# Unread 128x512 products on TensorE through an attention stage, and its output bias added by GpSimd

### Which function is being tuned?

```python
h = concatenate([patch_tokens(x), txt], axis=1)          # (32, 81, 128)
h = h + attention(layernorm(h))
h = h + experts(layernorm(h))                            # 64 experts, 4 per token

def attention(x):
    q, k, v = heads(split(x @ W_qkv + b_qkv))            # 8 heads of 16
    dots = einsum('bhid,bhjd->bhij', q, k) * 16 ** -0.5
    attn = softmax(dots * mask)
    out_attn = merge(einsum('bhij,bhjd->bhid', attn, v)) @ W_out + b_out
    # h_t = p * x_t + q * h_(t-1), summed over 16 states with weights gamma
    x_cema = moving_average(x, p_coeff, q_coeff, gamma)
    w = softmax(adaptive_weights)
    return w[0] * out_attn + w[1] * x_cema
```

### Which lines change?

A zero bf16 tile `beat` (128x512) is made by VectorE, and `keep_pace(out, times)` multiplies its first 128 columns with all 512, into a PSUM bank whose content is overwritten before it is read: 12 times before the first transposes, 8 times before the first chunk of the averages, 4 times before each chunk from the third on, and 3 times before the transposes of every image but the first. These products wait for what their place waits for and feed nothing. The product that added the bias row in `project_out` (a row of ones times `bias[0:1]`) is gone; in its place VectorE multiplies `bias` once by the attention's weight `mix[:, 0:1]`, and GpSimd adds it to all of `r` in 8 instructions of four images, after all 32 images are normalised; the first `add_cema` waits for these.

```diff
@@ -687,7 +687,7 @@
         r = r_home[0:N, :, :]
         ident = sb("ident_c", [PART, PART])
         bias = sb("bias", [N, D])
-        ones_row = sb("ones_row", [1, N])
+        beat = sb("beat", [PART, 512], BF16)
         mask = sb("mask", [N, N])
         pair_of = sb("pair_of", [D, 2])
         head_of = sb("head_of", [D, PAIRS, 2])
@@ -781,7 +781,7 @@
         B2 = ps_g[0:ROWS, 0, 0:COLS * D]
         ps_facts = [ps_s[:, 0, :], ps_s[:, 1, :], ps_p[:, 0, :]]
 
-        names = """setup_pool half_ok h_in h_rest bv_done bias_ok ones_ok st_ok m_gap m_ok var_ok rstd_ok shift_ok
+        names = """setup_pool half_ok h_in h_rest bv_done bias_ok bias_w r_base beat_ok ones_ok st_ok m_gap m_ok var_ok rstd_ok shift_ok
             xn_ok xn_rest hankel_in0 hankel_in1 toeplitz_ok cema_done cema_added
             x_turned xT_ok k_done k_ok q_done q_ok v_done v_ok vx_one
             s_first0 s_first1 s_done s_masked s_max p_part p_ok p_turned pT_ok o_done o_inv o_ok o_turned oT_ok w_done r_ok
@@ -1076,6 +1076,13 @@
                         nc.gpsimd.indirect_dma_start(
                             out=slots_dram, out_offset=bass.IndirectOffsetOnAxis(ap=slot[s % 2][:, k, c:c + 1], axis=0),
                             in_=rows[s % ROW_TILES][:, c, k, :], in_offset=None).then_inc(scattered[s % ROW_TILES], 16)
+            pool.wait_ge(q["bias_w"], 1)
+            pool.wait_ge(q["xn_ok"], MINE)
+            pool.wait_ge(q["xn_rest"], B - MINE)
+            for t in range(QUADS):
+                at_t = r[:, QUAD * t:QUAD * t + QUAD, :]
+                nc.gpsimd.tensor_tensor(at_t, at_t, bias[:, :].unsqueeze(1).to_broadcast([N, QUAD, D]), ALU.add
+                                        ).then_inc(q["r_base"], 1)
             root(0)
             pool.wait_ge(q["blank_out"], 16)
             for s in range(QUADS):
@@ -1093,8 +1100,12 @@
             pe.matmul(ps_f[0:N, 0, 0:D], b_cols[:, 2:3].to_broadcast([D, N]), wout_sb[:, :],
                       start=True, stop=True).then_inc(q["bv_done"], 1)
             pe.wait_ge(q["bias_ok"], 1)
-            pe.wait_ge(q["ones_ok"], 1)
             pe.wait_ge(q["setup_pool"], 7)
+
+            def keep_pace(out, times):
+
+                for _ in range(times):
+                    pe.matmul(out, beat[:, 0:PART], beat[:, :], start=True, stop=True)
 
             def turn_x(f):
                 have = QUAD * f + QUAD
@@ -1126,6 +1137,7 @@
                 pe.wait_ge(q["toeplitz_ok"], c + 1)
                 if c >= 2:
                     pe.wait_ge(q["cema_added"], c - 1)
+                    keep_pace((ps_l, ps_g)[c % 2][:, 0, :], 4)
                 for e in range(CHUNK):
                     mm = pe.matmul(C[c % 2][:, e, :], toeplitz[c][:, e, :], xn[:, :, c * CHUNK + e],
                                    start=(e == 0), stop=(e == CHUNK - 1), skip_group_check=True)
@@ -1150,6 +1162,7 @@
                 pe.wait_ge(q["p_ok"], i + 1)
                 if i >= 1:
                     pe.wait_ge(q["pT_ok"], 2 * i)
+                    keep_pace(ps_p[:, 0, :], 3)
                 for hf in range(2):
                     for hh in range(HALF):
                         mm = pe.transpose(ps_p[0:N, hf, N * hh:N * hh + N], prob[i % 2][:, HALF * hf + hh, :],
@@ -1175,8 +1188,7 @@
 
             def project_out(i):
                 pe.wait_ge(q["oT_ok"], i + 1)
-                pe.matmul(W, oT[i % 2], wout_sb[:, :], start=True, stop=False)
-                pe.matmul(W, ones_row[:, :], bias[0:1, :], start=False, stop=True).then_inc(q["w_done"], 1)
+                pe.matmul(W, oT[i % 2], wout_sb[:, :], start=True, stop=True).then_inc(q["w_done"], 1)
 
             def turn_xd(s):
                 pe.wait_ge(q["x_ok"], s + 1)
@@ -1217,6 +1229,9 @@
                                    start=(c == 0), stop=(c == COLS - 1), skip_group_check=True)
                 mm.then_inc(q["result"], 1)
 
+            pe.wait_ge(q["beat_ok"], 1)
+            pe.wait_ge(q["rstd_ok"], 1)
+            keep_pace(ps_p[:, 0, :], 12)
             turn_x(0)
             keys(0)
             queries(0)
@@ -1226,6 +1241,7 @@
             keys(1)
             pe.wait_ge(q["xn_ok"], MINE)
             pe.wait_ge(q["xn_rest"], B - MINE)
+            keep_pace(ps_p[:, 0, :], 8)
             cema(0)
             scores(1)
             queries(1)
@@ -1318,10 +1334,12 @@
         def _(dve):
             for u in range(2):
                 nc.vector.memset(vx[u][:, :, :, DK:DK + 1], 1.0).then_inc(q["vx_one"], 1)
-            nc.vector.memset(ones_row[:, :], 1.0).then_inc(q["ones_ok"], 1)
+            nc.vector.memset(beat[:, :], 0.0).then_inc(q["beat_ok"], 1)
             nc.vector.memset(running[:, :], 0.0).then_inc(q["running_zero"], 1)
             dve.wait_ge(q["bv_done"], 1)
             nc.vector.tensor_tensor(bias[:, :], ps_f[0:N, 0, 0:D], bout_row[:, :], ALU.add).then_inc(q["bias_ok"], 1)
+            dve.wait_ge(q["bias_ok"], 1)
+            nc.vector.tensor_scalar(bias[:, :], bias[:, :], mix[0:N, 0:1], None, ALU.mult).then_inc(q["bias_w"], 1)
             dve.wait_ge(q["setup_pool"], 7)
             nc.vector.tensor_reduce(pair_of[:, :], head_of[:, :, :].rearrange("p a h -> p h a"), AX.X, ALU.add
                                     ).then_inc(q["ones_ok"], 1)
@@ -1337,8 +1355,7 @@
                 if done:
                     dve.wait_ge(q["r_ok"], done)
                 if c == 0:
-                    dve.wait_ge(q["xn_ok"], MINE)
-                    dve.wait_ge(q["xn_rest"], B - MINE)
+                    dve.wait_ge(q["r_base"], QUADS)
                 at_c = r[:, :, CHUNK * c:CHUNK * c + CHUNK]
                 nc.vector.tensor_tensor(at_c, C[c % 2].rearrange("p e b -> p b e"), at_c, ALU.add
                                         ).then_inc(q["cema_added"], 1)
@@ -1527,7 +1544,7 @@
             dve.wait_ge(q["rstd_ok"], 1)
             centre(0, 8)
             shifts(dve, nc, shift, mean, rstd, q, 1, MINE, B)
-            dve.wait_ge(q["ones_ok"], 2)
+            dve.wait_ge(q["ones_ok"], 1)
             centre(8, 12)
             spread_keys(0)
             centre(12, MINE)
```

### Where does the old version spend its time?

How to read it: one execution, slowest core, us unless ns; L and a number is a source line. 1 busy time by engine, 2 the same in 40 slices (tenths; PEclk the granted TensorE clock), 3 DMA queues, 4 the chain that set the end, 5 groups by cost and what they waited for, 6 DMA issues and landing times. The chain is left out here.

```text
span 766.8 us, 15844 instructions
## 1 busy us (share of the span) xinstructions
PE 558.5 (73%) x3476; PEld 462.6 (60%) x3477; DVE 408.0 (53%) x1403; ACT 307.9 (40%) x932; POOL 286.7 (37%) x344
## 2 busy tenths in 40 slices
PE   0129921999998989989797977230799999998900
PEld 0019910788866767667575756230789888887800
DVE  2257828212325556464646364561467777776718
ACT  0012302353243534444444443210567777776700
POOL 2034514000000151506060516354377777777720
PEclk9999965555555555555555555555699999999965
DMA  8920026890040414141410001630233333332136
GB/s 158 176 71 12 19 72 142 217 160 13 0 128 1 135 28 131 33 128 33 131 30 24 27 27 31 174 113 26 64 79 85 97 93 90 89 96 53 41 110 237
DMA packets 80244, 64.70 MB, mean 84 GB/s; under 512 B 21971, under 2 KB 72556, under 8 KB 80205
## 3 DMA queue, kind: packets, MB, share of 16 engines
q1 hardware_dynamic: 67849, 48.04, 26.4%
q0 software_dynamic: 9472, 11.13, 5.2%
q10 hardware_dynamic: 2884, 5.05, 2.3%
HBM read 45.58 MB, written 22.69 MB: 89 GB/s over the span
## 5 line engine op out<-in xcount | busy, mean ns | idle before, releaser
L1758 POOL DMA_INDIRECT expert_results<-y_e,place_e x144 | 140.0, 972 | 56.8 <-issue 36.6
L1076 POOL DMA_INDIRECT expert_slots<-rows,slot x96 | 95.0, 990 | 171.4 <-DVE slot L1517 98.0
L1806 PE MATMUL ps_ey<-w_sb,hidT_e 128*128 x576 | 99.3, 296 | 6.8 <-DVE y_e L1871 3.2
L1796 PE MATMUL ps_eh<-xT_e,w_now 128*128 128x128 f32 x576 | 95.6, 290 | 0.7 <-ACT w_now L1830 0.6
L1806 PEld LDWEIGHTS ps_ey<-w_sb,hidT_e 128*128 128x128 f32 x576 | 76.9, 194 | 17.1 <-issue 12.1
L1796 PEld LDWEIGHTS ps_eh<-xT_e,w_now 128*128 128x128 f32 x576 | 77.9, 196 | 4.7 <-ACT w_now L1830 1.2
L1168 PEld LDWEIGHTS ps_o<-vx,w_sb 81*81 81x81 f32 x512 | 73.1, 256 | 11.3 <-issue 10.4
L1168 PE MATMUL ps_o<-vx,w_sb 81*81 81x17 f32 x512 | 74.5, 297 | 6.4 <-DVE r L1383 6.4
L897 ACT COPY w_sb<-ps_p 81x324 f32<-81x324 f32 x64 | 27.2, 425 | 125.7 <-PE ps_p L1155 121.9
L1383 DVE SCALAR_TENSOR_TENSOR r<-ps_o,mix,r 81x128 f32<-81x128 f32 x32 | 11.1, 347 | 114.5 <-PE ps_o L1179 114.5
L889 ACT ACTIVATE w_sb<-w_sb,low 81x81 f32<-81x81 f32 x256 | 68.2, 352 | 5.8 <-DVE low L1367 5.8
(11 more groups left out here) (226 smaller groups left out, 945.0 us busy)
## 6 DMA issues: line engine op xcount, KB each, us to landing
x_e<-expert_slots SPq DMA_DIRECT2D x144, 65.0 KB
w_sb<-in_L_ffn_W_dram SPq DMA_DIRECT2D x8, 1024.0 KB, 7.0
expert_slots<-blank SPq DMA_DIRECT2D x1, 4225.0 KB, 33.5
image<-in_x_dram SPq DMA_DIRECT2D x5, 756.0 KB, 27.5
w_sb<-impulse_response SPq DMA_DIRECT2D x8, 410.1 KB
w_sb<-expert_results SPq DMA_DIRECT2D x4, 648.0 KB
w_sb<-expert_results ACTq DMA_DIRECT2D x4, 648.0 KB
expert_results<-y_e,place_e POOLq DMA_INDIRECT x144
```

What stands on the lines that cost most here:

```text
L1076: nc.gpsimd.indirect_dma_start(out=slots_dram, out_offset=bass.IndirectOffsetOnAxis(ap=slot[s % 2][:, k, c:c + 1], axis=0), in_=rows[s % R ...
L1758: nc.gpsimd.indirect_dma_start(out=results_dram, out_offset=bass.IndirectOffsetOnAxis(ap=place[u][:, 0:1], axis=0), in_=y[u][:, :], in_off ...
L1796: mm = pe.matmul(ps_h[w][:, half, 0:TILE], w1_now[w][:, D * half:D * half + D], xT[w][:, :], start=True, stop=True)
L1806: mm = pe.matmul(ps_y[v][:, 0:D], hidT[v][:, half, :], w2[:, D * half:D * half + D], start=(half == 0), stop=(half == 1))
```

### How long did it take before?

| | before |
|---|---|
| time, median of 3 (lowest to highest) | 767.53 us (766.64 to 767.53) |
| profiled execution: its own time / its span | 768.71 us / 766.8 us |
| mean granted clock of TensorE | 0.684 |
| TensorE (PE) busy | 558.5 us, 73% |
| VectorE (DVE) busy | 408.0 us, 53% |
| ScalarE (ACT) busy | 307.9 us, 40% |
| GpSimd (POOL) busy | 286.7 us, 37% |

### What did the forecast say?

TensorE at half clock was taken to bound the attention; at the high level its 55.6 us become about 28 plus 3, so 60 us shrink to about 42, saving some 80 us over 200 to 470 us: 688 us, range 662 to 765.

### Faster or slower?

New time over old: 1.019, so slower.

The changed kernel takes 782.81 us (median of four runs, 775.22 to 785.50) against 767.09 us before (median of four): the ratio is 1.019, with a 95% interval of 1.011 to 1.027. The forecast of 688 us and its range are missed, and the time went the other way. The four runs spread more than those of the kernel before, and in step with the mean granted clock: 775.22 us at 0.705, 780.32 at 0.699, 785.29 and 785.50 at 0.691. The profiled execution took 780.32 us, with a span of 778.4 us.

The account below looks back on a forecast made before the run.

Parts of the forecast that it names:

- What bounds the stage: Attention, 260 to 320 us: TensorE bounds at half clock, busy 55.63 of 60 us, against 32.32 on VectorE.
- The two rows that the forecast took for the two levels: Twelve 128x128 products: 2.90 us at the low clock level, 1.74 us directly after a rise.
- The step that failed: Attention: twelve products at the start and eight before the averages raise the clock, three per image hold it, perhaps with falls.
- the mechanism of the forecast: Attention: added wide products raise TensorE's clock from 0.50 and hold it, so its work takes about half the time.
- The gain at the high level: Attention: TensorE's 55.6 us become about 28 plus 3, 60 us shrink to about 42; some 80 us saved over 200 to 470.
- The bias: Attention: the removed bias product, 0.71 us for each of 32 images, gives back 11 us at the high level.
- The rival that was named: Attention: the clock stays at, or returns to, 0.50, giving 790 us; slower was given 0.21.
- Its terms: At the low clock: 62 us of added products less 23 us of bias, partly hidden in waits, give 790 us.
- its price of a product: Each added 128x512 product: some 0.45 us at the low level, half at the high; 137 of them, 31 us at the high.
- That GpSimd's adds would delay the averages: Averages before the image loop: they gain little, since GpSimd's eight adds precede the first; no size given.

### Why was the prediction wrong?

**The main cause.** The kernel became slower because the three wide products per image, products of zeros that nothing reads, did not hold TensorE's high clock, so that nearly all the added products ran (109 of the 117 that the trace recorded) at the low level on the engine that bounds the attention. The mean granted clock was 0.50 in that loop before and 0.52 after, where 1.00 is 2.4 GHz. Removing only the 93 products that go with the images brought the time from 782.81 to 757.09 us; removing the other 44 as well brought it to 746.19 us.

**What bounds the stage: right.** The forecast took TensorE at 1.2 GHz as the bound of the attention, from 55.63 us busy in 60. The moved bias fits this: with the bias on GpSimd and no added products, 22.2 us go (768.38 to 746.19), and the 32 products removed had taken about 0.64 us each from start to start, 20 us. The two rows that the forecast took for the two levels, twelve products in 2.90 and in 1.74 us, differ in their weights (128 and 96 columns) and lie where the page shows the clock as full, so they do not show the levels by themselves; the same eight transposes in 1.29 us at the low level and 0.74 us at the high one, in the kernel with eight added products per image, do.

**The step that failed: that three products per image would hold the level.** The forecast had seen the clock rise after 4.00 us of 4 filled with 128x128 products, and reasoned that wide products at the start raise it and three per image keep it. The first half is right: the clock rose while the twelve first ones ran (a mean of 0.72 from 124 to 128 us), and again at 143 us, at the end of the eight ahead of the averages. The second half had no row behind it: the forecast's rows show what went before a rise, and that a stretch of 1.10 us busy in 4 went with a fall. The stretch of the kernel before that did keep the level, within the experts, ran products with 128x128 weights all the time, not three wide ones among narrow ones:

```profile
580.00:620.00 40.00, 39.35 (x288) 34.92 (x287) 29.92 (x127) 29.42 (x96) 30.24 (x32) 1.00 0.36 92
```

In the changed kernel it fell almost without a pause: from 143 to 146 us TensorE was busy all the time, on products of 32 columns and then on scores, for 0.95 us of the next one, and by 147 us the clock was back at 0.50. Some rises were of no use either: one from 375 us on fell into 2.24 us in which TensorE waited for VectorE.

**The amount was the matter.** With the three made eight at the same place the mean clock of the loop was 0.78 and the kernel took 731.96 us; with eight there and eight before the weighing it was 0.93 and 747.27 us; with the same three split, one before the transposes and two before the weighing, 0.55 and 764.30 us (one run each). So the mechanism of the forecast exists, and the change had too little of it; the place alone did not hold the level all through, though with the three split two rises lasted over two images each, and most of that run's gain lies there. Eight beat sixteen by 15 us although the clock was lower, in single runs, where runs of the changed kernel spread by 10 us; each product still takes TensorE's time, and that is the likely reason, not tried by itself.

**The gain at the high level: not refuted.** The forecast had 60 us shrink to 42 at the high level with three products per image, a factor of 0.70. The changed kernel was hardly ever there, so its time does not judge this term. With the three split in two places, two images at a mean clock of 0.91 took 11.93 us, where the same work of the group before took 18.89 us at 0.50: a factor of 0.63. The whole group of four, at a mean clock of 0.77, took 31.42 us against 40.15; in its third image TensorE waited 3.78 us for VectorE (2.48 us in the group before). More products use the gain up: with sixteen per image, and a clock of 0.93, the loop from the first image's accumulation to the last's took 288 us, against 290 us at 0.50 with none; with eight it took 273 us. The best measured kernel is 14 us below the one that only moved the bias.

**The bias: right at the low level.** The forecast put the removed product at 11 us for the high level, and at 23 us if the clock stayed low. The loop had the low level, and moving the bias alone gained 22.2 us. This gain hides inside the slower time.

**The rival that was named came about.** The forecast gave 790 us to the case in which the clock stays at or returns to the low level, and 0.21 to a slower kernel; 782.81 us were measured. Its terms, 62 us less 23 on top of 767.53, make some 807 us, and for the 17 us taken off as hidden in waits it had no row. Nor does its price of a product, 0.45 us, come out of the row that it names: two products of 64 columns took 0.38 us there, with the tail of the last, and eight times half of that is 1.5 us. That 0.43 us was measured is luck as far as that row goes. All 137 at 0.43 us make 59 us; measured are 36.6 us (746.19 to 782.81). The rest was hidden in waits or given back by the short rises; how it divides is not shown.

**That GpSimd's adds would delay the averages: no.** They take 9.85 us, are over at 143.4 us, and the first add of the averages, at 145.89 us, waited for TensorE.

**A fall without pauses.** In the changed kernel the level fell where TensorE's pauses summed to 0.05 us in 4 (143 to 147 us), and in the kernel before it stayed low over 49.31 us busy in 50:

```profile
150.00:200.00 50.00, 49.31 (x334) 44.89 (x333) 10.11 (x19) 19.18 (x48) 0.00 (x0) 0.50 0.59 81
```

The Trainium skill, "TensorE: Matmul & The Clock Gate", section "HAM oscillation — how this bites in real kernels", makes pauses of TensorE what brings the low level back. The fall in the trace had no such pause before it, and the measurement decides. What it is in the narrow products that leaves the clock low stays open.

### What carries over to other kernels?

A busy share near 90% does not tell that TensorE gets its high clock: read the granted clock of the stretch, and take a rise and a hold as two questions, each with its own evidence. Where products are added to raise the clock, measure several amounts and the kernel without any, since too few can simply cost time: here 137 of them, most at the low level, cost 36.6 us. Where one change holds two parts, time each alone: here one part gained 22 us, and the other on top of it lost 37 us.

### What did the runs show of the hardware?

A fall of the clock with TensorE busy throughout was not expected, nor that added work could make a kernel faster by this much: from three to eight unread products of 128x512 per image, 155 more in all, the time went from 782.81 to 731.96 us (one run). Zero operands raise the clock too: `beat` holds only zeros, and the level rose at 126 us while its first twelve products ran, after TensorE had waited for 16.22 us. The runs of a kernel whose clock comes and goes spread by 1.3% (775.22 to 785.50 us), where the kernel before, at 0.50 in this stage, spread by 0.2% beside them.
